# A fused attention and feed-forward kernel on one core: the linear-key transposes split around xlo, and first-unit work moved to the head

### Which function is being tuned?

```python
xn = _layernorm(x)
x = x + attn(xn) + ffn(xn)

# attn
x = _ln(x, ln1_w, ln1_b)
qk = _silu(x @ Wqk.T + bqk)
v = _silu(x @ Wv.T + bv)
heads = qk[..., None, :] * gamma + beta          # four heads, each through _rope
quad_att = einsum('bgid,bgjd->bgij', qq, qkk) / G + bias      # groups of 64 tokens
attn = relu(quad_att) ** 2
quad_out = einsum('bgij,bgje->bgie', attn, vg)
lin_kv = einsum('bgnd,bgne->bde', lk, vg) / n
lin_out = einsum('bgnd,bde->bgne', lq, lin_kv)
out = _silu(x @ Wg.T + bg) * (qo + lo)
out = _ln(out @ Wo.T + bo, ln2_w, ln2_b)

# ffn
xr = mu_r * x + (1.0 - mu_r) * x_prev
xk = mu_k * x + (1.0 - mu_k) * x_prev
out = sigmoid(xr @ W_r.T) * (square(relu(xk @ W_k.T)) @ W_v.T)
```

### What does the change do?

On VectorE the first unit's four linear-key transposes become three ahead of the mix and one behind `xlo` of the second unit; in later units two stand ahead of `xlo` and two behind it. `output_means()` moves from the first unit of the loop to the head, between `variances(1)` and the first unit's `Z`. On GpSimd `residuals(0)` moves to the head, ahead of `rstds(1)`; `squares(0)`, `rotary_inputs(1)` and the second unit's low queries come ahead of what they stood behind; in the loop `rotary_inputs(u + 1)` and the squares keep their places for later units.

```diff
@@ GpSimd
                                    ).then_inc(heads_built, 1)
+            residuals(0)
             rstds(1)
             half_ratios(1)
             ratios(1)
             steps(0)
             pool.wait_ge(mix_ready, 2)
             low_queries(0, step_ready, 1)
+            squares(0)
+            rotary_inputs(1)
 
             for u in range(units):
...
                 if u + 2 < units:
                     shifts(u + 2)
                     half_ratios(u + 2)
+                if u and u + 1 < units:
+                    rotary_inputs(u + 1)
                 if u + 1 < units:
-                    rotary_inputs(u + 1)
                     steps(u + 1)
                 if u + 2 < units:
                     ratios(u + 2)
-                squares(u)
-                if u == 0:
-                    residuals(0)
-                    pool.wait_ge(xb_ready, 1)
+                if u:
+                    squares(u)
                 if u + 1 < units:
-                    low_queries(u + 1, kact_ready, u + 1)
+                    if u:
+                        low_queries(u + 1, kact_ready, u + 1)
+                    else:
+                        low_queries(1, q_ready, 2)
                     rests(u)
@@ VectorE
-            def linear_keys(u):
-
-                dve.wait_ge(heads_done, u + 1)
-                if u:
-                    dve.wait_ge(kv_done, u)
+            def linear_keys(u, quarters):
+
+                if quarters[0] == 0:
+                    dve.wait_ge(heads_done, u + 1)
+                    if u:
+                        dve.wait_ge(kv_done, u)
                 by_token = p_heads[3 * QK:P, :].rearrange("p (t q j) -> p q t j", q=P // BLOCK, j=BLOCK)
-                for q4 in range(P // BLOCK):
+                for q4 in quarters:
                     dve.transpose(lk[q4 * BLOCK:(q4 + 1) * BLOCK, :, :], by_token[:, q4, :, :]
                                   ).then_inc(lk_ready, 1)
...
             variances(1)
+            output_means()
             dve.wait_ge(s_ready, 1)
             dve.wait_ge(cst_loaded, 16)
             dve.tensor_tensor(Z[0:2 * QK, :, :], s[:].rearrange("p (b n) -> p b n", b=NB),
...
             transposed_mixed()
-            linear_keys(0)
+            linear_keys(0, (0, 1, 2))
             mix(0)
 
             for u in range(units):
                 if u == 0:
                     low_part(1)
+                    linear_keys(0, (3,))
                     stats(2)
                     variances(2)
                     rescale(1)
-                    output_means()
                     low_kv(0)
                 else:
                     if u + 2 < units:
                         stats(u + 2)
                         variances(u + 2)
                     out_norm(u - 1)
-                    linear_keys(u)
+                    linear_keys(u, (0, 1))
                     if u + 1 < units:
                         low_part(u + 1)
+                    linear_keys(u, (2, 3))
+                    if u + 1 < units:
                         rescale(u + 1)
                     output(u - 1)
                     low_kv(u)
```

### Where does the old version spend its time?

The page is one execution under the profiler, slowest core; times in us unless marked ns, Lnnn a source line. Parts: engine busy times, 40 slices in busy tenths (PEclk is TensorE's granted clock), DMA queues, the critical chain, the costliest instruction groups (busy, mean ns, idle before and its releaser), DMA issues.

```text
span 126.7 us, 2949 instructions
## 1 busy us (share of the span) xinstructions
PE 118.1 (93%) x934; PEld 92.1 (73%) x934; DVE 98.8 (78%) x325; ACT 93.2 (74%) x193; POOL 85.0 (67%) x101
## 2 busy tenths in 40 slices
PE   6999979999699999999999999999999999999950
PEld 2445856697487976798589968797679868986940
DVE  0597999799968898679957996889864986679673
ACT  1548868997588788896889788878889683978240
POOL 5276347999874995769594987499576638468061
PEclk9999999999999999999999999999999999999995
DMA  3998430024030430214020602030021102100202
GB/s 109 278 127 114 151 109 8 0 61 129 0 88 3 84 103 8 80 48 142 5 83 11 166 10 82 9 103 1 9 77 56 53 0 83 26 0 0 85 0 83
DMA packets 12208, 8.18 MB, mean 65 GB/s; under 512 B 2081, under 2 KB 10786, under 8 KB 12194
## 3 DMA queue, kind: packets, MB, share of 16 engines
q1 hardware_dynamic: 10672, 6.80, 20.9%
q10 hardware_dynamic: 1522, 1.20, 3.8%
HBM read 5.36 MB, written 2.11 MB: 59 GB/s over the span
## 4 chain that ended last, share of the span: by engine, by line
PE 75%; DVE 14%; issue 4%; POOL 3%; ACT 1%; DVEq 0%; POOLq 0%; ACTq 0%
PE ps L993 11%; PE ps L1023 10%; PE ps L985 6%; PE ps L906 5%; PE ps L868 4%; PE ps L964 4%; PE ps L1012 4%; PE ps L974 4%; PE ps L931 4%; PE ps L903 3%; PE ps L904 3%; PE ps L956 3%; PE ps L899 3%; PE ps L1002 3%; PE ps L943 2%
## 5 line engine op out<-in xcount | busy, mean ns | idle before, releaser
L343 POOL TENSOR_TENSOR lqs<-qb,lqs 32x512 fp32r<-32x512 f32 x8 | 10.5, 1309 | 13.0 <-ACT lqs L705 11.1
L993 PEld LDWEIGHTS ps<-a,v 128*128 128x128 f32 x128 | 14.9, 192 | 3.3 <-issue 3.3
L993 PE MATMUL ps<-a,v 128*128 128x128 f32 x128 | 16.4, 282 | 0.0
L1023 PE MATMUL ps<-wo,gated 128*128 128x128 f32 x128 | 15.7, 276 | 0.1
L332 POOL TENSOR_TENSOR Z<-s,cst 64x512 f32<-64x512 f32 x7 | 9.6, 1376 | 8.5 <-ACT s L693 8.5
L1023 PEld LDWEIGHTS ps<-wo,gated 128*128 128x128 f32 x128 | 14.9, 192 | 0.3 <-issue 0.3
L530 DVE TENSOR_TENSOR gated<-ps,g 128x512 f32<-128x512 f32 x14 | 9.0, 686 | 6.9 <-PE ps L1002 6.9
L366 POOL TENSOR_TENSOR rest<-ffn,xb 128x512 f32<-128x512 f32 x8 | 10.2, 1279 | 5.4 <-DVE ffn L538 4.5
L735 ACT ACTIVATE v<-ps 128x512 f32<-128x512 f32 x16 | 9.4, 595 | 6.0 <-PE ps L943 5.2
L295 POOL TENSOR_TENSOR rstd<-var,mhalf 128x8 f32<-128x8 f32 x7 | 11.6, 1656 | 2.8 <-DVE var L442 1.8
L903 PE MATMUL ps<-xhi,whi 128*128 128x512 f32 x24 | 12.9, 538 | 0.3 <-issue 0.3
(11 more groups left out here) (102 smaller groups left out, 313.8 us busy)
## 6 DMA issues: line engine op xcount, KB each, us to landing
X<-in_x SPq DMA_DIRECT2D x7, 256.0 KB, 4.0
Q<-ratio_rows SPq DMA_DIRECT2D x7, 256.0 KB, 3.4
out_y<-Y SPq DMA_DIRECT2D x7, 256.0 KB, 2.5
lqs<-lqs ACTq DMA_DIRECT2D x8, 64.0 KB, 1.9
ratio_rows<-qT SPq DMA_DIRECT2D x28, 0.5 KB
w<-in_weights SPq DMA_DIRECT2D x1, 320.0 KB, 10.9
w<-in_weights SPq DMA_DIRECT2D x1, 288.0 KB, 4.1
row<-in_rows ACTq DMA_DIRECT2D x1, 192.0 KB, 6.3
```

What stands on the lines that cost most here:

```text
L343: pool.tensor_tensor(lqs[QK:2 * QK, :], qb[0:QK, :], lqs[0:QK, :].bitcast(F32), ALU.subtract).then_inc(lq_ready, 1)
L993: pe.matmul(p_att[:, c, tile(t)], v[:, t, c * P:(c + 1) * P], a2[:, t, :], start=(t == 0), stop=False, skip_group_check=True)
L1023: last = pe.matmul(bank[:, tile(t)], gated[:, c, tile(t)], wo[:, c, :], start=False, stop=(c == EC - 1), skip_group_check=True)
```

### How long did it take before?

| | |
|---|---|
| median of 3 runs | 128.84 us (128.81 to 131.31) |
| the profiled execution | 128.48 us, span 126.7 us |
| TensorE busy | 118.1 us (93% of the span) |
| VectorE busy | 98.8 us (78%) |
| ScalarE busy | 93.2 us (74%) |
| GpSimd busy | 85.0 us (67%) |
| chain that ended last | TensorE 75%, VectorE 14%, issue 4%, GpSimd 3% |

### What happened to the run time?

Run time went up by 9.0%.

The changed kernel takes 140.21 us (median of 4 runs, 140.15 to 141.19); the ratio to before is 1.090, 95% interval 1.082 to 1.098: slower, and above the predicted range. The profiled execution took 140.15 us, with a span of 138.3 us against 126.7. Runs of one kernel fall into a faster and a slower group, for the kernel before at 128.35 to 129.55 us and at 130.4 to 131.95, and times are compared within the faster one.

What follows compares the result with a forecast made beforehand. The prediction took TensorE as busy almost without a gap from the second unit, leaving only the head and first two units to matter. It summed 128.84 + 5.0 - 0.9 = 132.9 us and predicted 133.0 us, range 131.3 to 135.2.

Steps and rivals of the forecast that it cites:

- the term for the later units: Loop, later units: TensorE never waited for xlo there, so splitting the transposes gains nothing.
- The head: VectorE stands still for the weights until about 15.2 us, spends 0.86 on the means, begins Z at about 16.1.
- the lower clock: TensorE's idle stretch of about 5 us could lower its clock; not priced, it widens the range's top.
- the 0.9 us to be saved at xlo: Second unit: xlo comes 0.69 us forward; with the means gone, 0.9 of TensorE's 1.1 us wait is saved.
- off the chain: On GpSimd the squares, the residual and the low queries move without touching the chain; no size given.
- the delay of Z: Head: the first Z begins 5.0 us later, and the delay reaches the end whole.
- the saving: Second unit: 0.9 us of TensorE's wait for xlo, taken off the sum.

### Why was the prediction wrong?

- **The main cause of the outcome is in the loop, where the prediction saw nothing: the split of the transposes.** With the split kept and the output means put back into the first unit the kernel took 136.0 us, with both undone 128.5: 7.5 of the 11.8 us by which the changed kernel (140.2) lies above the latter. Y, the last step of the output norm, is four short instructions on VectorE; Z, the rotary product of the next unit, is one of 1.26 us on GpSimd. Before, TensorE's weight load waited 0.40 us for xlo in these units, and Z, which needs the product with xlo, came late with it. With two transposes behind xlo, Y comes 0.84 us later after the start of xlo (2.04 in place of 1.20), Z only 0.48 (2.53 in place of 2.05). So Z began 0.49 us behind the first Y in place of 0.85, and the four Y need 1.13. A Y that starts while Z (or the `step` behind it) runs ends only about when that does: 1.38 and 1.12 us in place of 0.34. Four Y took 2.95 us, the second half of `kvs` came late, TensorE waited for it 7.3 us in six units, and a unit took 15.04 in place of 13.70 us. Holding Z back until Y was written, with the split in place, gave Y its 1.13 us again and took the kernel from 140.2 to 131.5 us: it is the overlap, not the order on VectorE, that costs.
- **The step that failed** is the term for the later units, which the prediction put at nothing: "In later units TensorE never waited for xlo, so the split gains nothing there". It measured 7.5 us of loss. Both halves of the sentence were wrong, too. The prediction read the waits of matmuls alone; the weight loads waited 0.40 us for xlo in each of four later units, and where that wait was absent a unit took 13.46 us in place of 13.70 (with Z held back in five units, before the change in one, between the linear products at 92.42 and 105.89 us). So there was about 1 us to gain, and it was outweighed by the collision of Y with Z, which the prediction did not look for. The trace of before held the warning: the last of the four Y began at 49.3 us and Z at 49.38, and in the second unit `xk` and `xr`, of the same kind of operation, had taken 1.42 and 1.76 us beside GpSimd's squares and residual, against 0.75 alone.
- The Trainium skill, in "SBUF — State Buffer", section "Who interferes with whom", says that a VectorE instruction with two SBUF inputs contends with a GpSimd instruction that reads SBUF. The Trainium skill, in "SBUF — State Buffer", section "Summary: rules for kernel authors", adds that the second of the two to issue fully blocks until the first finishes. The trace agrees: Y reads `o1` and `rest` from SBUF and stretched to 1.38 us; `kvs`, with one input in PSUM, stayed at 0.42 us each whatever GpSimd did. It agrees the other way round as well: Z, begun during the last Y, took 1.41 us before, and 1.26 when begun freely.
- **The head: right mechanism, sizes off.** The prediction had VectorE wait for the late weights, the first Z begin 5.0 us later, and this delay reach the end whole. VectorE did wait, but the weights landed after 9.5 us instead of 10.9, and Z was 3.5 us late. With the means early and the transposes whole the kernel took 132.6 us, 4.2 above the kernel with both undone. In the profiled executions of these two Z was 3.6 us later (15.05 and 11.44), and the way from Z to the first linear product took 12.56 us in place of 11.37. The clock falls in that stretch: from 16 to 20 us it was granted at 0.50 against 1.00. The changed kernel, where the lower level lasted 3.4 us in place of 6.8, took 11.80 us for the same way. So the lower clock goes with 0.4 to 1.2 us, which the prediction named but left out of its sum.
- **Of the 0.9 us to be saved at xlo little was left.** The waits for xlo (1.1 us) and xk (0.8) went, but TensorE waited 1.3 us for ScalarE's value biases instead. With the means early and the transposes whole, the way from the first linear product to the second took 15.01 us against 15.30 before: 0.3 saved. That the squares move "off the chain" was wrong, and Z, which moved with them, was not named. In the first unit both now stand on GpSimd ahead of the power (which makes `rstd`, the scale of the input norm); it began at 25.73 us, when Z ended, though its input was ready by 24.5. ScalarE waited 1.07 us for the shift behind it, and the value biases stood behind that in one chain. With both edits undone the wait for the value biases was still 0.8 us.
- The forecast of 133.0 us is close to what the head alone measured (132.6), and that is partly luck: the delay of Z was put too high by 1.5 us and the saving too high by 0.6, and the clock cost what the sum left out. The whole kernel's 140.2 us came from the loop, which the sum missed.

### What carries over to other kernels?

Before moving an instruction that has slack, look at what runs beside it at its new place, on the engine it may contend with: here 0.36 us less distance between two instructions that share no data went with 1.34 us more in each of five units. Before calling a wait absent, read TensorE's weight loads as well as its matmuls: 0.40 us on a weight load went with 0.24 us in the unit's time while the matmuls showed no wait. When an early wait is removed, the engines behind it come forward and meet others; a wait that keeps two such instructions apart can be worth more than it costs (8.7 us here). And moving the reader of a load forward needs the time of its landing, with a margin: here the landing moved by 1.4 us between profiled executions.

### What was not expected of the hardware?

- A held instruction shows as a busy one. VectorE's busy time rose by 9.3 us, from 98.8 to 108.1, while Y alone rose by 10.3 (10.0 to 20.3); the list of waits has no line for it. The hold repeats: when `step` followed Z on GpSimd at once, the fourth Y was held again, for 1.12 us.
- The landing of the same 320 KB, issued at the same time, lay between 9.5 and 10.9 us after issue in six profiled executions.
